# Two attention layers on one core: the last head summed by TensorE alone, and layer 1's maxima from 64-row halves of the array

## The chip, the cores and the metric

One NeuronCore of a Trainium2 chip runs the whole program. The metric is device time in microseconds (us), the median of the runs shown.

## The reference

`x` is 8 images of 512 channels by 1024 pixels. Layer 0 is group norm, then attention with 8 heads of 64 channels, a projection and the residual; layer 1 is attention with one head of 64 channels for queries and keys (the same projection for both) and 512 for values. Cut to what matters:

```python
xn = group_norm(x, norm_w, norm_b)
q, k, v = split(einsum('bchw,oc->bohw', xn, qkv_w))
attn = softmax(einsum('bct,bcs->bts', q * scale, k * scale))
h = einsum('bts,bcs->bct', attn, v)
x = einsum('bchw,oc->bohw', h, proj_w) + proj_b + x
# layer 1
q = k = einsum('dc,bcn->bdn', Wq, x) + bq
energy = einsum('bdn,bdm->bnm', q, k)
out = einsum('bcj,bij->bci', Wv x + bv, softmax(energy))
x = gamma * out + x
```

## The kernel before

Every float is split into a high part (rounded to the type that TensorE reads at full speed, `fp32r`) and a low part (the rest), and a product is high x high + high x low + low x high: three matmuls (`product`, L1420 to L1422). `hh`, `xh`, `eh` are high parts, `hl`, `xl`, `el` low ones. Each matmul streams 512 columns.

The loop over images runs on all engines, tied by semaphores; the order on each engine is written out by hand. In an image, layer 0 goes head by head (`h` 0 to 7), a head in 8 tiles (`j` 0 to 7); a tile is two blocks of 128 keys against 512 queries, tiles 0 to 3 for the first half of the queries (`n` = 0), 4 to 7 for the second. For tile `i`: `head_scores` (L1478, L1479, four matmuls) fills bank pair `s0` or `s1`, ScalarE writes `exp` rounded into `eh` (L853) and exact in place (L856), VectorE writes the difference `el` (L1175). TensorE adds into two banks of `acc`: `head_pv_hi` (L1540) multiplies `eh` with [v high, v low] into the first, 128 rows; `head_pv_lo` (L1556) multiplies `el` with [v high, ones] into the second. So the high x low term and the high x high term stand in separate rows and are added later, and the denominators need the sum of `eh` as well: GpSimdE adds most of the `eh` tiles up (L709, L712), ScalarE and GpSimdE split the sum (`high_sum` L892, `low_sum` L718), and TensorE multiplies it with ones (`head_summed`, L1566, L1568); `head_sums` (L1528) does so directly for tiles that GpSimdE leaves. At each half of a head ScalarE copies the first bank (`copy_a`, L902) and the second (`copy_b`) out before TensorE goes on.

Heads 0 to 6 are then merged, scaled and split by GpSimdE and ScalarE (`merge_head`, `scale_head`, `head_hi` L925, `low_head` L750), and `place_head` on the SP queue (L567) moves the parts to the rows from which the projection reads them. The last head (`LAST` = 7) is finished in place, in `PIECES` of 256 queries: `add_b`, `add_rest`, `invert_piece` (L1210), `normalise_piece`, `tail_hi_piece`, `low_piece`. `project_last` with `p` = 3 (heads 6 and 7) waits for both. The list `TAIL` gives the order of the last projection matmuls.

Then layer 1: `project_g` (queries and keys), the values `v1`, and among them the maxima, which the softmax subtracts: `max_part` (L1472) computes two matmuls for each of 8 tiles of queries, one for each half of the keys, over all 128 rows: rows 0 to 63 of `k_hl` hold the high parts of the keys and rows 64 to 127 the low ones, and `q_hh` holds the high parts of the queries in both halves. VectorE takes the maxima (L1118, L1120). The stationary operand there is every fourth column of `q_hh`.

Of the kernel before, what the change touches and what calls it, by code (L numbers as in the profile page):

```python
# [8 lines left out]
P = 128  # L9
# [53 lines left out]
PIECES = tuple((n, slice(i * HALF // 2, (i + 1) * HALF // 2)) for n in range(NH) for i in range(2))  # L63
# [105 lines left out]
DVE_LINKS = 5  # L169
PIECE_LINKS = 2  # L170

UNITS = NH * HEADS - 1


def summed_tiles(h, n):

    return QT - 2 if (h, n) == (LAST, 1) else QT - 1


def steps_before(i):  # L180

    tiles = [divmod(t, QT) for t in range(min(i, HEADS * ST))]
    return sum(1 + (t > 0) for unit, t in tiles if t < summed_tiles(*divmod(unit, NH)))
# [31 lines left out]
def attention_kernel(nc, x, wqk, wv, wv1, wp, wq1, pb, norm_w, norm_b, bv1, bq1, gamma, group, out):  # L215
    with ExitStack() as ctx:
# [14 lines left out]
        with ExitStack() as shared:  # L231
# [60 lines left out]
        tail_scaled = [sem(f"tail_scaled{n}") for n in range(NH)]  # L292
        tail_inverse, tail_hi, tail_lo, tail_end_lo = (
            sem(n) for n in ("tail_inverse", "tail_hi", "tail_lo", "tail_end_lo")
# [10 lines left out]
        wp2_loaded, wp2_read, tail_rest = sem("wp2_loaded"), sem("wp2_read"), sem("tail_rest")  # L305
        h_added, h_scaled, h_hi, h_lo, h_in = (sem(n) for n in ("h_added", "h_scaled", "h_hi", "h_lo", "h_in"))
        tail_added, tail_a = sem("tail_added"), sem("tail_a")
# [33 lines left out]
        def ones_after(h):  # L341

            return block[:, 0 : P if h == LAST else D + 2]

        def sum_of(h, n):

            return hf[:, half(1)] if n and h < LAST else e_add[:]
# [65 lines left out]
        def _(sp):  # L413
# [157 lines left out]
            def image(b, image_x, image_out, next_x):  # L571
                for h in range(HEADS):
# [10 lines left out]
                    if h == LAST:  # L583
                        wait_filled(b, LAST_PROJECT)
                        load_wv1(0)
                        place_head(b, h - 2)
# [4 lines left out]
                    if h == LAST:  # L591
                        load_wp(3)
# [25 lines left out]
                    if h == LAST:  # L618
                        place_head(b, LAST - 1)
                        sp.wait_ge(wp1_read, b + 1)  # L620
                        load_wv1(1)
# [50 lines left out]
        def _(pool):  # L672
# [22 lines left out]
            def image(b, last):  # L695
# [9 lines left out]
                def add_tile(h, j):  # L705
                    pool.wait_ge(e_hi, b * TILES + h * ST + j + 1)
                    e, total = eh[j % 2], sum_of(h, j // QT)
# [6 lines left out]
                def low_sum(h, n):  # L714
                    unit = (b * HEADS + h) * NH + n
                    pool.wait_ge(add_hi, unit + 1)
                    pool.wait_ge(b_filled, unit)
                    nc.gpsimd.tensor_tensor(e_low[:], sum_of(h, n), e_high[:].bitcast(F32), ALU.subtract).then_inc(add_lo, 1)  # L718
                    pool.wait_ge(add_lo, unit + 1)
# [11 lines left out]

                def add_rest():

                    pool.wait_ge(tail_rest, NH * b + 1)
                    c = half(1)
                    nc.gpsimd.tensor_tensor(hf[D:P, c], hf[D:P, c], ha[D:P, half(0)], ALU.add).then_inc(tail_rest, 1)
                    pool.wait_ge(tail_rest, NH * b + 2)
# [17 lines left out]
                for h in range(HEADS):  # L755
# [4 lines left out]
                    if h == LAST:  # L760
                        low_head(h - 2)
                    add_tile(h, 2)
                    if 1 < h < LAST:
                        low_head(h - 2)
                    if h:
                        merge_head(h - 1)
                    if h == LAST:
                        low_sum(h, 0)
                    add_tile(h, QT)
                    if h < LAST:  # L770
                        low_sum(h, 0)
                    else:
                        scale_head(h - 1)
                    add_tile(h, QT + 1)
                    if 0 < h < LAST:
                        scale_head(h - 1)
                    if h < LAST:
                        add_tile(h, QT + 2)
                add_rest()
                low_sum(LAST, 1)  # L780
                low_head(LAST - 1)
                assert steps[0] == ADD_STEPS, steps
                r = rows_of(LAST)

                def scale_piece(i):
                    c = tail_columns(i)
                    pool.wait_ge(tail_inverse, b * 2 + i + 1)
                    nc.gpsimd.tensor_tensor(hf[r, c], hf[r, c], ha[r, PIECES[i][1]], ALU.mult).then_inc(tail_scaled[0], 1)
                    pool.wait_ge(tail_scaled[0], b * 2 + i + 1)

                def low_piece(i):
# [4 lines left out]

                scale_piece(0)
                scale_piece(1)
                for i in range(3):
                    low_piece(i)  # L800
# [19 lines left out]
        def _(act):  # L820
# [66 lines left out]
            def image(b, last):  # L887
                def high_sum(h, n):
                    unit = (b * HEADS + h) * NH + n
                    act.wait_ge(e_added, b * ADD_STEPS + steps_before(h * ST + (n + 1) * QT))  # L890
                    act.wait_ge(b_filled, unit)
                    nc.scalar.activation(e_high[:], sum_of(h, n), ACT.Copy).then_inc(add_hi, 1)  # L892
# [11 lines left out]
                def copy_b(h, n):  # L904
                    act.wait_ge(b_filled, (b * HEADS + h) * NH + n + 1)
                    ps = bank["acc"][:, half(1)]
                    if h == LAST:

                        act.wait_ge(add_lo, (b * HEADS + LAST) * NH)
                        nc.scalar.activation(hf[0:D, half(1)], ps[D:P, :], ACT.Copy).then_inc(b_taken, 1)  # L910
                    elif n == 0:
# [15 lines left out]
                def tail_hi_piece(i):  # L927
                    act.wait_ge(tail_scaled[i // 2], b * 2 + i % 2 + 1)
# [3 lines left out]
                for h in range(HEADS):  # L932
                    for j in range(ST):
# [5 lines left out]
                        if j == QT - 1 or (j == ST - 1 and h < LAST):  # L939
                            copy_a(h, j // QT)  # L940
                        if j == QT - 1:
                            high_sum(h, 0)
                        if j == (ST - 2 if h == LAST else ST - 1):
                            high_sum(h, 1)
# [4 lines left out]
                        if j == QT:  # L949
# [9 lines left out]
                head_hi(LAST - 1)  # L959
                act.wait_ge(hi_done, 1 + b * TILES + HEADS * ST)  # L960
                act.wait_ge(h_scaled, (b + 1) * LAST)
                nc.scalar.activation(ha[D:P, half(1)], bank["acc"][0:D, half(0)], ACT.Copy).then_inc(tail_a, 1)
                tail_hi_piece(0)
                tail_hi_piece(1)
                tail_hi_piece(2)
                mid_hi_part(0, 0)
                mid_hi_part(1, 0)
                tail_hi_piece(3)
# [62 lines left out]
        def _(dve):  # L1031
# [123 lines left out]
            def image(b, last):  # L1155
# [41 lines left out]
                def add_b():  # L1197

                    dve.wait_ge(b_filled, (b * HEADS + LAST) * NH + 1)
                    dve.wait_ge(a_taken, (b + 1) * UNITS)  # L1200

                    dve.wait_ge(add_lo, (b * HEADS + LAST) * NH)
                    nc.vector.tensor_tensor(
                        hf[D:P, half(1)], bank["acc"][0:D, half(1)], ha[0:D, half(0)], ALU.add
                    ).then_inc(tail_rest, 1)

                def invert_piece(i):
                    dve.wait_ge(b_taken, (b + 1) * UNITS)
                    dve.wait_ge(tail_rest, NH * (b + 1))
                    nc.vector.reciprocal(ha[D:P, PIECES[i][1]], hf[0:D, tail_columns(i)]).then_inc(tail_inverse, 1)  # L1210

                def piece_link(ins):
# [576 lines left out]
```

## Time and profile before

| | us |
|---|---|
| median of 3 runs (2935.88 to 2936.36) | 2936.21 |
| the profiled execution | 2934.3 |
| its span | 2932.5 |
| TensorE busy | 2808.5 |
| VectorE busy | 2173.7 |
| ScalarE busy | 1717.7 |
| GpSimdE busy | 1424.9 |

The granted TensorE clock is 0.991 of full speed over the span. The busy time of TensorE is a union of overlapping matmuls, so it is a share of time in which at least one was under way, not of the array's peak. The third image is used for all timelines; its last head begins at about 988 us and its layer 1 at 1034 us.

### The profile page before, as it was taken

What the parts mean: (1) busy time and instruction counts of PE and PEld (TensorE: products, weight loads), DVE (VectorE), ACT (ScalarE), POOL (GpSimd) and SP (SyncE); (2) the same over time, 40 slices, a digit from 0 to 9 for tenths busy, and PEclk for the clock granted to TensorE, in tenths of its full rate; (3) what the DMA queues carried; (4) which work ended last, traced back from release to release, by engine and by line L of the source; (5) the groups of instructions that cost most, each with busy time, mean ns of one, the idle gap of its engine ahead of it and who ended that gap; (6) DMA issues with size and microseconds to landing.
All of it is one profiled execution on the core that took longest, in us unless ns stands there. A gap on an engine that the chain in (4) does not pass through costs nothing.

```text
span 2932.5 us, 36045 instructions
## 1 busy us (share of the span) xinstructions
PE 2808.5 (96%) x11664; PEld 2174.4 (74%) x11664; DVE 2173.7 (74%) x3438; ACT 1717.7 (59%) x2275; POOL 1424.9 (49%) x1119
## 2 busy tenths in 40 slices
PE   5999999999999999998999989999999998999987
PEld 4777787767877677776777768777687776777766
DVE  5787767877688776887768877688776887768875
ACT  3677437764377643776437764377544775457743
POOL 2577116770267702776037750377513774137731
PEclk9999999999999999999999999999999999999999
DMA  8343223432244322443124431344313543135320
GB/s 307 104 118 102 80 72 104 110 96 80 72 118 105 93 72 78 126 105 87 65 79 130 116 91 45 96 126 104 106 44 85 139 100 94 44 90 137 89 58 29
DMA packets 170970, 285.54 MB, mean 97 GB/s; under 512 B 71200, under 2 KB 71328, under 8 KB 167328
## 3 DMA queue, kind: packets, MB, share of 16 engines
q1 hardware_dynamic: 170784, 283.25, 34.4%
q8 instruction: 94, 1.54, 0.2%
q14 instruction: 92, 0.75, 0.1%
HBM read 135.08 MB, written 28.02 MB: 56 GB/s over the span
## 4 chain that ended last, share of the span: by engine, by line
PE 87%; DMA 3%; POOL 3%; DVE 2%; issue 2%; SPq 2%; ACT 2%; POOLq 0%; ACTq 0%; DVEq 0%
PE ps_s L1478 10%; PE ps_s L1479 8%; PE ps_misc L1472 8%; PE ps_acc L1540 7%; PE ps_acc L1556 7%; PE ps_misc L1420 7%; PE ps_misc L1422 6%; PE ps_misc L1421 6%; PE ps_s L1420 4%; PE ps_s L1421 4%; PE ps_s L1422 4%; PE ps_acc L1709 2%; PE ps_misc L1709 2%; PE ps_acc L1700 2%; PE ps_acc L1699 2%; PE ps_misc L1699 2%
## 5 line engine op out<-in xcount | busy, mean ns | idle before, releaser
L853 ACT ACTIVATE eh<-ps_s 128x1024 fp32r<-128x1024 f32 (+1 forms) x640 | 602.2, 941 | 587.3 <-PE ps_s L1479 543.7
L1120 DVE TENSOR_REDUCE mx_half<-ps_misc 128x1 f32<-128x512 f32 x992 | 681.1, 690 | 298.6 <-PE ps_misc L1472 274.2
L1175 DVE TENSOR_TENSOR el<-ps_s,eh 128x512 fp32r<-128x512 f32 x1024 | 693.8, 681 | 56.9 <-ACT ps_s L856 55.4
L856 ACT ACTIVATE ps_s<-ps_s 128x1024 f32<-128x1024 f32 (+1 forms) x640 | 598.7, 936 | 0.0
L1540 PE MATMUL ps_acc<-eh,v_all 128*128 128x512 f32 x1024 | 399.0, 399 | 18.8 <-ACT ha L902 18.8
L712 POOL TENSOR_TENSOR e_add<-e_add,eh 128x512 f32<-128x512 f32 x272 | 350.9, 1290 | 97.5 <-ACT eh L853 85.6
L1478 PE MATMUL ps_s<-q_hh,k_hl 128*128 128x512 f32 x896 | 374.4, 418 | 13.2 <-DVE el L1175 5.6
L1479 PE MATMUL ps_s<-q_lm,k_h 65*128 65x512 f32 x896 | 358.1, 400 | 0.0
L1556 PE MATMUL ps_acc<-el,v_all 128*66 128x512 f32 (+1 forms) x1024 | 323.7, 397 | 7.5 <-DVE el L1175 7.5
L712 POOL TENSOR_TENSOR hf<-hf,eh 128x512 f32<-128x512 f32 x224 | 289.1, 1291 | 35.3 <-ACT eh L853 22.7
L709 POOL TENSOR_TENSOR e_add<-eh 128x512 f32<-128x512 f32 x72 | 93.1, 1293 | 430.7 <-ACT eh L853 430.1
L1472 PE MATMUL ps_misc<-k_hl,q_hh 128*128 128x512 f32 x736 | 289.7, 402 | 0.0
L842 ACT ACTIVATE v_all<-ps_s 128x512 fp32r<-128x512 f32 x128 | 76.7, 599 | 313.1 <-PE ps_s L1422 313.1
L1472 PEld LDWEIGHTS ps_misc<-k_hl,q_hh 128*128 128x128 f32 x736 | 224.6, 309 | 40.7 <-issue 2.8
L1420 PE MATMUL ps_misc<-xh,w_qk 128*128 128x512 f32 x576 | 236.6, 411 | 12.6 <-DVE xl L1085 9.4
L1478 PEld LDWEIGHTS ps_s<-q_hh,k_hl 128*128 128x128 f32 x896 | 170.9, 191 | 86.2 <-DVE el L1175 35.3
L1540 PEld LDWEIGHTS ps_acc<-eh,v_all 128*128 128x128 f32 x1024 | 195.1, 191 | 52.9 <-ACT ha L902 22.3
L1422 PE MATMUL ps_misc<-xh,w_qk 128*128 128x512 f32 x576 | 227.3, 395 | 0.0
L1421 PE MATMUL ps_misc<-xl,w_qk 128*128 128x512 f32 x576 | 227.3, 395 | 0.0
L682 POOL TENSOR_TENSOR gm<-gm 128x4 f32<-128x4 f32 x8 | 8.2, 1020 | 436.1 <-DVE gm L1073 436.1
L1556 PEld LDWEIGHTS ps_acc<-el,v_all 128*66 128x66 f32 (+1 forms) x1024 | 146.0, 144 | 80.7 <-DVE el L1175 10.9
L812 POOL TENSOR_TENSOR x_mid<-hl_f,x_mid 128x512 f32<-128x512 f32 x32 | 54.3, 1709 | 305.3 <-DVE hl_f L1320 305.3
(177 smaller groups left out, 5724.9 us busy)
## 6 DMA issues: line engine op xcount, KB each, us to landing
w_qk<-qk_hl SPq DMA_DIRECT2D x70, 512.0 KB, 4.3
w_v<-v_hl SPq DMA_DIRECT2D x22, 1024.0 KB, 5.4
x_in<-in_x SPq DMA_DIRECT2D x8, 2048.0 KB, 8.3
x_mid<-in_x SPq DMA_DIRECT2D x8, 2048.0 KB, 11.4
out<-x_mid SPq DMA_DIRECT2D x16, 1024.0 KB, 4.5
ha_other<-ha SPq DMA_DIRECT2D x112, 128.0 KB, 2.6
ha<-rden_row SPq DMA_DIRECT2D x112, 128.0 KB, 3.0
k_hl<-q_hh SPq DMA_DIRECT2D x96, 128.0 KB, 2.3
```

What stands on the lines that cost most here:

```text
L712: added(nc.gpsimd.tensor_tensor(total, total, e[:, half(a)].bitcast(F32), ALU.add))
L853: nc.scalar.activation(eh[i % 2][:, 0:width], src, ACT.Exp, scale=scale).then_inc(e_hi, 1)
L856: nc.scalar.activation(src, src, ACT.Exp, scale=scale).then_inc(e_full, 1)
L1120: drain(nc.vector.reduce_max(mx_half[h % 2][:, t, n : n + 1], misc(pair), AX_X), what)
L1175: low = nc.vector.tensor_tensor(el[i % 2][:, c], bank[S[j % 2]][:, c], eh[i % 2][:, c].bitcast(F32), ALU.subtract)
L1420: nc.tensor.matmul(ps, w_high, m_high, start=start, stop=False)
L1421: nc.tensor.matmul(ps, w_high, m_low, start=False, stop=False)
L1472: last = nc.tensor.matmul(ps, q_hh[s][:, queries], k_hl[s][:, half(n)], start=True, stop=True)
L1478: nc.tensor.matmul(ps, k_hl[s][:, keys], q_hh[s][:, half(n)], start=True, stop=False)
L1479: return nc.tensor.matmul(ps, k_h1[h % 2][0 : D + 1, keys], q_lm[s][0 : D + 1, half(n)], start=False, stop=True)
L1540: last = nc.tensor.matmul(a_bank, head_high_v(h, key), eh[i % 2][:, half(a)], start=t == 0 and a == 0, stop=t == QT - 1 and a == 1)
L1556: last = nc.tensor.matmul(b_bank[0 : w.shape[1], :], w, el[i % 2][:, half(a)], start=t == 0 and a == 0, stop=False)
```

## The change

Four parts. (1) In the last head TensorE sums everything: for each block of keys [v high, ones] x `eh` (128 columns of weights), v low x `eh` (64 columns, into rows 0 to 63 of the same bank) and [v high, ones] x `el` go into one bank for each half of the queries. GpSimdE's sums, `head_sums`, `head_summed`, the copies and the additions of this head are gone. (2) The first half of its queries is normalised in four pieces of 128 while tiles 4 to 7 run. (3) Head 6 (and each earlier one) is rounded one head sooner, at tile 6 of the next head (`head_hi(h - 1)`), and SP's `load_wp(3)`, `load_wv1(0)` and `place_head` change places. (4) Layer 1's maxima take the high parts alone: the first half of the keys is contracted over rows 0 to 63, the second over rows 64 to 127, each into its own bank.

```diff
-PIECES = tuple((n, slice(i * HALF // 2, (i + 1) * HALF // 2)) for n in range(NH) for i in range(2))
+FIRST_PIECES = 4
+PIECES = tuple(
+    (n, slice(i * HALF // pieces, (i + 1) * HALF // pieces)) for n, pieces in enumerate((FIRST_PIECES, 2)) for i in range(pieces)
+)
...
-UNITS = NH * HEADS - 1
+UNITS = NH * LAST
...
-    return QT - 2 if (h, n) == (LAST, 1) else QT - 1
+    return QT - 1 if h < LAST else 0
...
+        def last_v_low(j):
+
+            return v_all[:, v_start(j, LAST) : v_start(j, LAST) + D]
...
-                        if h > 1 and j == 1:
-                            head_hi(h - 2)
+                        if h == LAST and j > QT:
+                            tail_hi_piece(j - QT - 1)
+                        if h and j == ST - 2:
+                            head_hi(h - 1)
...
                 def normalise_piece(i):
...
+                    r, c = rows_of(LAST), tail_columns(i)
+                    ps = bank["acc"][:, half(n)]
...
+                    link(nc.vector.reciprocal(hf[r, c], ps[D:P, piece]))
+                    nc.vector.tensor_tensor(hf[r, c], ps[0:D, piece], hf[r, c], ALU.mult).then_inc(
+                        drained["acc"] if i == len(PIECES) - 1 else tail_scaled, 1
+                    )
...
-                        if h == LAST and j >= QT + 2:
-                            invert_piece(j - QT - 2)
+                        if h == LAST and j >= QT:
+                            if j == QT:
+                                dve.wait_ge(pv_done, 1 + b * TILES + LAST * ST + QT)
+                            normalise_piece(j - QT)
...
-                    last = nc.tensor.matmul(ps, q_hh[s][:, queries], k_hl[s][:, half(n)], start=True, stop=True)
+                    if h < HEADS:
+                        last = nc.tensor.matmul(ps, q_hh[s][:, queries], k_hl[s][:, half(n)], start=True, stop=True)
+                    else:
+
+                        rows = rows_of(n)
+                        last = nc.tensor.matmul(
+                            ps, q_hh[s][rows, queries], (k_hl, q_hh)[n][s][rows, half(n)], start=True, stop=True
+                        )
...
+                def last_pv_hi(j, a):
+
+                    i = LAST * ST + j
+                    if (j, a) == (0, 0):
+                        pe.wait_ge(a_taken, (b + 1) * UNITS)
+                    if (j, a) == (QT, 0):
+                        pe.wait_ge(b_taken, (b + 1) * UNITS)
+                    if a == 0:
+                        pe.wait_ge(e_hi, b * TILES + i + 1)
+                    key, n = key_tiles(j)[a]
+                    ps, moving = bank["acc"][:, half(n)], eh[i % 2][:, half(a)]
+                    nc.tensor.matmul(ps, head_low_v(LAST, key), moving, start=key == 0, stop=False)
+                    last = nc.tensor.matmul(ps[0:D, :], last_v_low(key), moving, start=False, stop=False)
+                    if a:
+                        last.then_inc(hi_done, 1)
+
+                def last_pv_lo(j):
+                    i = LAST * ST + j
+                    wait_drained(b, ("s", LAST, j))
+                    for a, (key, n) in enumerate(key_tiles(j)):
+                        last = nc.tensor.matmul(
+                            bank["acc"][:, half(n)], head_low_v(LAST, key), el[i % 2][:, half(a)],
+                            start=False, stop=key == ST - 1,
+                        )
+                    last.then_inc(pv_done, 1)
```

The program of before holds 11,650 matmuls, that of the change 11,698. Of the latter 128 have 64 columns of weights (16 in each image) and 128 have 64 rows (16 in each image, half of them in rows 64 to 127); all matmuls of before take more than 64 of both, and use the array as 128 x 128.

On TensorE, the third tile of the last head (first the scores of the next tile, then this tile's `eh`, then the `el` of the one ahead) stands before as

```order
L1478 MATMUL ps_s1<-q_hh1,k_hl1 128x512
L1479 MATMUL ps_s1<-q_lm1,k_h11 128x512
L1478 MATMUL ps_s1<-q_hh1,k_hl1 128x512
L1479 MATMUL ps_s1<-q_lm1,k_h11 128x512
L1540 MATMUL ps_acc<-eh0,v_all 128x512 x2
L1556 MATMUL ps_acc<-el1,v_all 128x512 x2
```

and now as

```order
L1432 MATMUL ps_s1<-q_hh1,k_hl1 128x512
L1433 MATMUL ps_s1<-q_lm1,k_h11 128x512
L1432 MATMUL ps_s1<-q_hh1,k_hl1 128x512
L1433 MATMUL ps_s1<-q_lm1,k_h11 128x512
L1510 MATMUL ps_acc<-eh0,v_all 128x512
L1511 MATMUL ps_acc<-eh0,v_all 64x512
L1510 MATMUL ps_acc<-eh0,v_all 128x512
L1511 MATMUL ps_acc<-eh0,v_all 64x512
L1519 MATMUL ps_acc<-el1,v_all 128x512 x2
```

Each tile has two matmuls more, each with 64 columns of weights and a full one on either side.

On ScalarE, the end of the last head: before, `head_high` of head 6 (L925) stands behind the last tile's exponentials and the last `e_high`:

```order
L853 ACTIVATE eh1<-ps_s1 128x1024
L856 ACTIVATE ps_s1<-ps_s1 128x1024
L892 ACTIVATE e_high<-e_add 128x512
L925 ACTIVATE head_high<-hf 128x512
L962 ACTIVATE ha<-ps_acc 64x512
```

Now it stands (L897) behind the last tile's exponentials and the second piece of the last head:

```order
L829 ACTIVATE eh1<-ps_s1 128x1024
L832 ACTIVATE ps_s1<-ps_s1 128x1024
L905 ACTIVATE k_hl0<-hf 64x128
L897 ACTIVATE head_high<-hf 128x512
L905 ACTIVATE k_hl0<-hf 64x128 x2
L905 ACTIVATE k_hl0<-hf 64x256
```

It keeps its place behind the exponentials of tile 7; only `e_high` ahead of it is exchanged for a piece of 128 queries.

## Rows read from the trace of the kernel before

**Rows 1.** The page of the profile: span, busy time, the chain that ended last.

```profile
span 2932.5 us, 36045 instructions
...
PE 2808.5 (96%) x11664; PEld 2174.4 (74%) x11664; DVE 2173.7 (74%) x3438; ACT 1717.7 (59%) x2275; POOL 1424.9 (49%) x1119
...
PE 87%; DMA 3%; POOL 3%; DVE 2%; issue 2%; SPq 2%; ACT 2%; POOLq 0%; ACTq 0%; DVEq 0%
```

**Rows 2.** Groups by line and form; busy us, mean ns of one | idle before.

```profile
L1540 PE MATMUL ps_acc<-eh,v_all 128*128 128x512 f32 x1024 | 399.0, 399 | 18.8 <-ACT ha L902 18.8
...
L1540 PEld LDWEIGHTS ps_acc<-eh,v_all 128*128 128x128 f32 x1024 | 195.1, 191 | 52.9 <-ACT ha L902 22.3
...
L1556 PEld LDWEIGHTS ps_acc<-el,v_all 128*66 128x66 f32 x896 | 122.0, 136 | 62.6
...
L1472 PEld LDWEIGHTS ps_misc<-k_hl,q_hh 128*128 128x128 f32 x736 | 224.6, 309 | 40.7 <-issue 2.8 <-DVE mx_half L1120 0.3
```

**Rows 3.** TensorE's timeline, last head of the third image; start, duration, idle before.

```profile
990.94 0.42 PE L1478 MATMUL ps_s<-q_hh,k_hl 128*128 128x512 f32 x1
...
997.61 0.62 PE L1556 MATMUL ps_acc<-el,v_all 128*128 128x512 f32 x2
998.95 0.50 PE L1478 MATMUL ps_s<-q_hh,k_hl 128*128 128x512 f32 x1 [0.71 <-DVE el L1175]
...
1002.14 0.40 PE L1479 MATMUL ps_s<-q_lm,k_h 65*128 65x512 f32 x1
1004.88 0.73 PE L1540 MATMUL ps_acc<-eh,v_all 128*128 128x512 f32 x2 [2.33 <-ACT ha L902]
...
1005.91 0.40 PE L1566 MATMUL ps_acc<-e_high,block 128*128 128x512 f32 x1
1006.82 0.80 PE L1568 MATMUL ps_acc<-e_low,block 128*128 128x512 f32 x1 [0.51 <-POOL e_low L718]
1007.41 0.63 PE L1478 MATMUL ps_s<-q_hh,k_hl 128*128 128x512 f32 x1
1007.84 0.63 PE L1479 MATMUL ps_s<-q_lm,k_h 65*128 65x512 f32 x1
...
1012.10 0.63 PE L1478 MATMUL ps_s<-q_hh,k_hl 128*128 128x512 f32 x1
```

**Rows 4.** Windows of the same stretch: length, busy us, granted clock, DMA share, GB/s.

```profile
990.90:1006.00 15.10, 12.06 (x50) 8.62 (x49) 8.57 (x15) 11.71 (x16) 10.95 (x10) 1.00 0.56 158
1006.20:1013.00 6.80, 6.29 (x16) 4.85 (x16) 3.26 (x5) 3.50 (x5) 5.07 (x5) 0.50 0.40 116
```

**Rows 5.** ScalarE, GpSimdE and VectorE timelines of the same head.

```profile
1002.37 1.02 ACT L853 ACTIVATE eh<-ps_s 128x1024 fp32r<-128x1024 f32 x1 [2.43 <-POOL e_add L712]
...
1004.24 0.59 ACT L902 ACTIVATE ha<-ps_acc 128x512 f32<-128x512 f32 x1
...
1013.72 1.03 ACT L853 ACTIVATE eh<-ps_s 128x1024 fp32r<-128x1024 f32 x1 [2.42 <-PE ps_s L1479]
1014.64 1.02 ACT L856 ACTIVATE ps_s<-ps_s 128x1024 f32<-128x1024 f32 x1
...
1016.10 0.62 ACT L925 ACTIVATE head_high<-hf 128x512 fp32r<-128x512 f32 x1
...
1017.71 1.28 POOL L750 TENSOR_TENSOR head_low<-hf,head_high 128x512 fp32r<-128x512 f32 x1
...
1004.35 1.29 DVE L1175 TENSOR_TENSOR el<-ps_s,eh 128x512 fp32r<-128x512 f32 x2 [3.08 <-ACT ps_s L856]
...
1015.07 1.75 DVE L1210 RECIPROCAL ha<-hf 64x256 f32<-64x256 f32 x1 [2.45 <-POOL hf L736]
```

**Rows 6.** TensorE's timeline behind the last head, to layer 1.

```profile
1023.26 0.47 PE L1420 MATMUL ps_misc<-k_hl,q_lm 128*128 128x512 f32 x1 [1.82 <-DMA q_hh<-head_low]
1023.57 0.40 PE L1421 MATMUL ps_misc<-q_hh,q_lm 128*128 128x512 f32 x1
...
1032.65 0.39 PE L1422 MATMUL ps_s<-k_hl,q_lm 128*128 128x512 f32 x1
1033.69 0.47 PE L1420 MATMUL ps_misc<-xh,w_qk 128*128 128x512 f32 x1 [0.65 <-issue]
```

**Rows 7.** TensorE's timeline in layer 1's maxima, same image.

```profile
1055.10 0.40 PE L1422 MATMUL ps_s<-w_v,xl 128*128 128x512 f32 x1
1055.33 0.63 PE L1472 MATMUL ps_acc<-k_hl,q_hh 128*128 128x512 f32 x2
1055.80 0.96 PE L1472 MATMUL ps_misc<-k_hl,q_hh 128*128 128x512 f32 x2
1056.60 0.39 PE L1420 MATMUL ps_s<-w_v,xh 128*128 128x512 f32 x1
...
1058.03 0.85 PE L1472 MATMUL ps_acc<-k_hl,q_hh 128*128 128x512 f32 x2
1058.72 0.39 PE L1420 MATMUL ps_s<-w_v,xh 128*128 128x512 f32 x1
```

More of the change, by code:

```diff
@@ L168, with summed_tiles @@
 START_LINKS = 5
-DVE_LINKS = 5
-PIECE_LINKS = 2
-UNITS = NH * HEADS - 1
-def summed_tiles(h, n):
-    return QT - 2 if (h, n) == (LAST, 1) else QT - 1
+DVE_LINKS = 5 + len(PIECES)
+UNITS = NH * LAST
+def summed_tiles(h):
+    return QT - 1 if h < LAST else 0
 def steps_before(i):
     tiles = [divmod(t, QT) for t in range(min(i, HEADS * ST))]
-    return sum(1 + (t > 0) for unit, t in tiles if t < summed_tiles(*divmod(unit, NH)))
+    return sum(1 + (t > 0) for unit, t in tiles if t < summed_tiles(unit // NH))
 ADD_STEPS = steps_before(HEADS * ST)
@@ L291, in attention_kernel @@
         g_hi, max_ready, row_back = sem("g_hi"), sem("max_ready"), [sem(f"row_back{n}") for n in range(NH)]
-        tail_scaled = [sem(f"tail_scaled{n}") for n in range(NH)]
-        tail_inverse, tail_hi, tail_lo, tail_end_lo = (
-            sem(n) for n in ("tail_inverse", "tail_hi", "tail_lo", "tail_end_lo")
+        tail_scaled, tail_hi, tail_lo, tail_end_lo = (
+            sem(n) for n in ("tail_scaled", "tail_hi", "tail_lo", "tail_end_lo")
         )
@@ L339, in head_low_v, with sum_of @@
             return v_all[:, start : start + (P if h == LAST else D + 2)]
[L341 to L347, printed above, removed]
+        def last_v_low(j):
+            return v_all[:, v_start(j, LAST) : v_start(j, LAST) + D]
+        ones_after = block[:, 0 : D + 2]
+        def sum_of(n):
+            return hf[:, half(1)] if n else e_add[:]
         def den_row(h):
@@ L583, in image @@
                     if h == LAST:
+                        place_head(b, h - 2)
                         wait_filled(b, LAST_PROJECT)
-                        load_wv1(0)
-                        place_head(b, h - 2)
+                        load_wp(3)
                     if h:
@@ L619, in image @@
                         place_head(b, LAST - 1)
+                        load_wv1(0)
                         sp.wait_ge(wp1_read, b + 1)
@@ L753, in low_head @@
                     pool.wait_ge(h_lo, done + 1)
-                for h in range(HEADS):
+                for h in range(LAST):
                     add_tile(h, 0)
@@ L938, in image @@
                             head_exp_full(i + 1)
-                        if j == QT - 1 or (j == ST - 1 and h < LAST):
+                        if h < LAST and j % QT == QT - 1:
                             copy_a(h, j // QT)
[L941 to L944, printed above, removed]
+                            high_sum(h, j // QT)
                         if split:
@@ L957, in mid_hi_part @@
                     nc.scalar.activation(xh[:, m, half(n)], x_mid[:, m, half(n)], ACT.Copy).then_inc(mid_hi, 1)
[L959 to L965, printed above, removed]
+                tail_hi_piece(FIRST_PIECES - 1)
+                tail_hi_piece(FIRST_PIECES)
                 mid_hi_part(0, 0)
                 mid_hi_part(1, 0)
-                tail_hi_piece(3)
+                tail_hi_piece(FIRST_PIECES + 1)
                 for m in range(2, KT):
@@ L1526, in head_sums @@
                     for a in range(2):
-                        w = ones_after(h)
-                        nc.tensor.matmul(b_bank[0 : w.shape[1], :], w, eh[i % 2][:, half(a)], start=False, stop=False)
+                        nc.tensor.matmul(b_bank[0 : D + 2, :], ones_after, eh[i % 2][:, half(a)], start=False, stop=False)
                 def head_pv_hi(h, j, a):
```

155 lines of the change are left out of this document (55 added, 100 removed).

## The prediction

> **What bounds the kernel now.** I read the page first: TensorE is busy for 96% of the span and makes up 87% of the chain that ended last; VectorE follows with 74% [rows 1]. So matmuls, and the places where TensorE waits, set the time. A matmul of 512 columns is shown with a mean of 0.40 us [rows 2], but they overlap: in a plain stretch one starts 0.23 us after the other (1055.10 to 1055.33, two in 0.47 to 1055.80) [rows 7]. That 0.23 is the price of a matmul where nothing waits. The load of its weights (0.19 us shown for 128 columns, 0.31 for the strided ones of the maxima, 0.14 for 66) [rows 2] lies under the matmul ahead. Where it can't, it costs: after a wait the second matmul starts 0.31 us behind the first (1023.26 to 1023.57), 0.08 more than usual [rows 6], and with strided weights 0.46 behind (0.85 for two, of which the last takes 0.39), 0.23 more [rows 7].
>
> Next I read TensorE's timeline through the last head of the third image. From the scores of tile 1 (990.94) to those of tile 7 (1012.10) it takes 21.2 us for 61 matmuls [rows 3], which would be 14.0 us at 0.23. The rest is in three places. One, 0.71 us idle for VectorE's `el`. Two, 2.33 us idle at tile 4 [rows 3]: ScalarE's copy of the bank stands behind exponentials that waited 2.43 us for GpSimdE's sums to free `eh` [rows 5]. Three, 0.51 us for `e_low` and then a half clock: from 1006.2 to 1013.0 the granted clock is 0.50, that is 1.2 GHz instead of 2.4, right behind those waits [rows 4], and matmuls start 0.43 apart (1007.41 to 1007.84) [rows 3]. Behind the loop TensorE waits 1.82 us for the DMA that places head 6 (1023.26), and layer 1 starts at 1033.69 [rows 6].
>
> **The last head, its waits.** The sums are gone, and with them waits two and three and the half clock. Wait one stays: it comes from exponentials and `el` alone, and ends at 998.95 [rows 3]. The matmuls from tile 1's scores to tile 7's are now 69 (8 more): 69 x 0.23 = 15.9 us, which puts tile 7's scores at 1006.8 instead of 1012.1. Can the others keep up with 2.3 us for a tile of ten matmuls? ScalarE needs 2 x 0.92 = 1.84 (1013.72 to 1014.64) [rows 5] and a small piece. VectorE needs 1.29 for `el` [rows 5], and from tile 4 a reciprocal of 128 queries and a multiplication; a reciprocal of 256 takes 1.75 [rows 5], so I estimate 0.9 and 0.3, in all 2.5. That is about level, a few tenths over four tiles; I leave it out.
>
> **What comes next in the tail.** `project_last` of heads 6 and 7 waits for both. Head 7's pieces come early now. Head 6 doesn't: `head_high` is still behind tile 7's exponentials. In the trace of before these begin 1.62 us after tile 7's scores (1012.10 to 1013.72) and end 3.5 us after them (1014.64 + 1.02) [rows 3, 5]; `head_high` 0.6 and GpSimdE's `head_low` 1.28 follow [rows 5]; from the end of `head_low` (1018.99) to the matmul that waited for the DMAs (1023.26) are 4.3 us [rows 5, 6]. With a piece of about 0.3 ahead of it the sum is 3.5 + 0.3 + 0.6 + 1.3 + 4.3 = 10.0 us, say 10.1. Before it was 11.2. TensorE's own work from tile 7's scores to that matmul is 33 matmuls, 7.6 us, so the DMA still ends the wait, at 1006.8 + 10.1 = 1016.9: 6.4 us earlier than 1023.26. From there to layer 1 are 10.4 us [rows 6], 42 matmuls and the residual additions, unchanged. So without any further cost the last head gives back 6.4 us an image.
>
> Nothing else moves in heads 1 to 6: at tile 6 of a head ScalarE is idle behind the exponentials, and 0.6 us for `head_high` fit there; if they didn't, the loop of a head would grow by some tenths. On SP, `place_head(5)`, `load_wp(3)` and `load_wv1(0)` change places, all with several us to spare; what would wait for SP's queue is `place_head(6)`, which is now ahead of `load_wv1(0)`.
>
> **What the new shapes cost.** This decides the sign. No matmul of before uses less than the full array, so no row shows a change between a full one and one with 64 columns or 64 rows. 66 columns (L1556) show nothing special. From below: a change costs nothing. From above: the matmul ahead must be finished, and the load can't start before; then each change costs 0.40 - 0.23 = 0.17 us [rows 2, 7] plus the load, in full 0.19 or 0.31 (0.14 for 64 columns). In between: finished, and the load exposed as far as after a wait, 0.08 for a plain load, 0.05 for 64 columns (by its length), 0.23 for a strided one [rows 2, 6, 7]. I take this middle one: an array with another partition of rows or columns is most like one that starts anew behind a wait, and those rows show what that costs.
>
> The Trainium skill, in "TensorEngine Tiling (Array Packing)", section Key Properties, says the same of the mechanism: changing the tiling mode, not just the tile, drains TensorE. No run so far shows it here; by that rule the changes are paid, without it the time would be that of the first rival.
>
> In the last head each of the 16 matmuls with 64 columns stands alone between full ones, so it costs two changes: 0.17 + 0.05 + 0.17 + 0.08 = about 0.45 us. Twelve lie ahead of tile 7's scores: 5.4 us, to 1012.2. Four lie behind, 1.8 us on top of 7.6, which the 10.1 us of head 6 cover. So that matmul comes at 1022.3: 1.0 us gained an image instead of 6.4.
>
> In layer 1 the 8 pairs make 7 groups, since two stand together (1055.33 and 1055.80) [rows 7]. A group costs 0.17 + 0.23 going in and 0.17 + 0.08 coming out, 0.65; 7 x 0.65 = 4.5 us. Some 0.7 of that was idle anyway, where VectorE's maxima hold TensorE (1055.80 to 1056.60 is 0.80 for two, 1058.03 to 1058.72 0.69) [rows 7]. That leaves 3.8 us. VectorE's work is the same. Two halves side by side give nothing here: the second's strided load takes as long as the first's matmul (0.31 shown, and two such matmuls without a wait start 0.23 apart) [rows 2, 7].
>
> Sum: 8 x (3.8 - 1.0) = +22 us. The profiled execution took 2934.3 us, its span 2932.5, and the median is 1.9 above it; so 2936.2 + 22 = 2958.
>
> **Rivals.** *The shapes are free* (faster). For it: nothing in the trace speaks against it; against it: nothing shows it. Then the last head gives 6.4 us an image, 51 us, and the maxima nothing: 2885. If the two halves of a pair also run side by side, the second of each costs nothing, 8 x 8 x 0.23 = 15 us more: 2870. It is so if a lone matmul with 64 columns starts 0.23 us behind the one ahead and the next 0.23 behind it. The skill's "TensorE: Matmul & The Clock Gate", Part 3, says that matmuls in different row groups run concurrently, some 4 ns apart; that is this branch, and it would give the 15 us.
>
> *A part of it* (faster): the array only runs empty, or only the load is exposed, about 0.1 us a change. Lone ones 0.2: 2.4 us, tile 7's scores at 1009.2, the waiting matmul at 1019.3, 4.0 gained; groups 7 x 0.23 = 1.6 lost. 8 x -2.4 = -19: 2917.
>
> *The whole load is exposed* (slower): 0.17 + 0.14 + 0.17 + 0.19 = 0.67 for a lone one, 8.0 us in the loop, tile 7's scores at 1014.8, TensorE's tail 7.6 + 2.7 = 10.3: 1.8 lost; groups about 0.9, 6.3 less 0.7. 8 x 7.4 = +59: 2995. The point at which gain becomes loss is about 0.17 us a change.
>
> *A new wait or the half clock* (slower): if the short gaps of the changes take the granted clock down in the last head, as the waits did at 1006.2, each window of 6.8 us costs 3.4 [rows 4], twice an image 54 us more: above 3000. Each gap is short, the one before it was 2.33 us; I give it little.
>
> *The change doesn't do what it says*: the DMA of head 6 came last before and still does; if its 4.3 us grew behind other transfers, the last head would gain less still. It is within the range.
>
> **The numbers.** The changes paid, 0.53. This case reaches from "finished" alone, 0.17 each (lone ones 0.34: 4.1 us in the loop, 2.3 gained an image; groups 7 x 0.34 less 0.7, 1.7 lost; 8 x -0.6 = -5 us, 2931) to the whole load, 2995; of the 0.53, 0.08 falls within 0.2%. Free, 0.26. A part, 0.13. Half clock or another wait, 0.08. 0.2% is 5.9 us, about what a measurement of this kernel can tell from no change. Faster: 0.26 + 0.13 = 0.39; same 0.08; slower 0.45 + 0.08 = 0.53. The likeliest case has 2931 to 2995 for itself. The range must take in the free case, so 2872 to 3000: out of it are side-by-side halves at best and the half clock.
>
> **What the profile of the change would show.** L1511 (64 columns): its start behind L1510, and the next start behind it; 0.23 each is free, together 0.45 more than that is paid at my price. Tile 7's scores: at 15.9 us behind tile 1's if free, 21.3 if paid. The wait for `head_low`'s DMA stays ahead of the first matmul with heads 6 and 7. No half clock in the last head. L1424: the starts of a pair (same time: side by side) and of the `w_v` matmul behind. The sum is wrong first of all if a change costs something else than 0.17 us and the exposed load; next if ScalarE or VectorE can't follow at 2.3 us a tile.

## The result: 41 us faster, where 22 us slower were forecast

The change takes 2894.85 us (median of 4 runs, 2891.39 to 2895.22), the kernel before 2936.28 beside it (2935.88 to 2939.32): a ratio of 0.9854, 95% interval 0.9837 to 0.9871. The forecast of 2958 lay on the wrong side; nearest was the rival "the shapes are free", 2885. The page of after answers to [rows 1]:

```profile
span 2893.4 us, 35901 instructions
...
PE 2813.9 (97%) x11712; PEld 2161.5 (75%) x11712; DVE 2168.3 (75%) x3454; ACT 1700.9 (59%) x2251; POOL 1302.3 (45%) x1031
...
PE 92%; DMA 2%; DVE 2%; issue 1%; SPq 1%; POOL 1%; ACT 1%; POOLq 0%; DVEq 0%; ACTq 0%
```

TensorE is busy for about as long (2813.9 us, before 2808.5) in a shorter span; the chain holds less of GpSimdE and of DMA. What went was waiting.

**The 64-column matmuls (L1511).** TensorE's timeline at tile 1 of the last head, third image; start, duration, idle before. It answers to [rows 3].

```profile
980.44 0.41 PE L1432 MATMUL ps_s<-q_hh,k_hl 128*128 128x512 f32 x1
...
981.40 0.40 PE L1510 MATMUL ps_acc<-eh,v_all 128*128 128x512 f32 x1
981.64 0.40 PE L1511 MATMUL ps_acc<-eh,v_all 128*64 128x512 f32 x1
981.88 0.39 PE L1420 MATMUL ps_misc<-k_hl,q_hh 128*128 128x512 f32 x1
...
988.89 0.50 PE L1432 MATMUL ps_s<-q_hh,k_hl 128*128 128x512 f32 x1
...
996.65 0.39 PE L1432 MATMUL ps_s<-q_hh,k_hl 128*128 128x512 f32 x1
```

The 64-column one starts 0.24 us behind the full one, and the next full one 0.24 behind it: no price. Tile 7's scores come 16.2 us after tile 1's, where the sum without a price was 15.9 and mine was 21.3. The weight loads of the same place show why:

```profile
981.40 0.14 PEld L1511 LDWEIGHTS ps_acc<-eh,v_all 128*64 128x64 f32 x1
981.64 0.31 PEld L1420 LDWEIGHTS ps_misc<-k_hl,q_hh 128*128 128x128 f32 x1
```

Each load starts together with the matmul ahead (that of L1511 at 981.40, for its matmul at 981.64; the next at 981.64, for 981.88), so all of it lies under work.

**The tail.** The same timeline behind the last head, answering to [rows 6], and two stretches of it (length, busy us of PE, PEld, DVE, ACT and POOL, granted clock, DMA share, GB/s), answering to [rows 4]:

```profile
1004.03 0.39 PE L1369 MATMUL ps_s<-x_r,xl 128*128 128x512 f32 x1
1006.45 0.55 PE L1367 MATMUL ps_misc<-k_hl,q_lm 128*128 128x512 f32 x1 [2.04 <-DMA q_hh<-head_low]
1006.79 0.63 PE L1368 MATMUL ps_misc<-q_hh,q_lm 128*128 128x512 f32 x1
1007.22 0.63 PE L1369 MATMUL ps_misc<-k_hl,q_lm 128*128 128x512 f32 x1
...
1017.70 0.39 PE L1367 MATMUL ps_misc<-xh,w_qk 128*128 128x512 f32 x1
```

```profile
980.40:996.60 16.20, 16.20 (x70) 12.20 (x70) 11.55 (x20) 13.34 (x16) 4.32 (x4) 1.00 0.39 99
1006.84:1010.20 3.36, 3.36 (x10) 2.62 (x9) 1.70 (x3) 0.94 (x2) 0.00 (x0) 0.51 0.93 375
```

The loop runs at the full clock. The wait for `head_low`'s DMA ends 9.8 us after tile 7's scores (10.1 forecast, 11.2 before). Right behind it the granted clock is at the lower level, 1.2 GHz, for 3.4 us, matmuls 0.43 apart (1006.79 to 1007.22). This half clock stands there in six of the eight images. Layer 1 so starts 11.25 us behind that matmul instead of 10.4; in the first two images, which have the wait too (2.4 and 2.0 us) but no half clock, it starts 9.99 and 9.98 us behind it.

**The 64-row maxima (L1424).** TensorE's timeline around a lone query tile of layer 1, and its weight loads, answering to [rows 7]:

```profile
1029.71 0.39 PE L1369 MATMUL ps_s<-w_v,xl 128*128 128x512 f32 x1
1030.03 0.62 PE L1424 MATMUL ps_misc<-k_hl,q_hh 64*128 64x512 f32 x1
1030.04 0.62 PE L1424 MATMUL ps_misc<-q_hh 64*128 64x512 f32 x1
1030.58 0.50 PE L1367 MATMUL ps_s<-w_v,xh 128*128 128x512 f32 x1
1030.92 0.39 PE L1368 MATMUL ps_s<-w_v,xh 128*128 128x512 f32 x1
```

```profile
1029.49 0.19 PEld L1369 LDWEIGHTS ps_s<-w_v,xl 128*128 128x128 f32 x1
1030.03 0.31 PEld L1424 LDWEIGHTS ps_misc<-k_hl,q_hh 64*128 64x128 f32 x1 [0.35 <-issue]
1030.04 0.31 PEld L1424 LDWEIGHTS ps_misc<-q_hh 64*128 64x128 f32 x1
1030.58 0.19 PEld L1367 LDWEIGHTS ps_s<-w_v,xh 128*128 128x128 f32 x1 [0.24 <-issue]
```

Here three things stand together. The two matmuls of a pair, one for each half of the keys, run side by side (0.01 us apart). No load is ahead of its matmul at the change: none starts between 1029.49 and 1030.03, and again none until 1030.58, with "issue" as the only releaser. And the matmuls stand 0.32, 0.55 and 0.34 us apart. A group below is the matmuls of one or more such query tiles, and its time goes from the last full matmul ahead to the second one behind: here 1.21 us (1029.71 to 1030.92). The full array takes 0.93 for the same (below).

### The profile page after: what moved, and what is told of

The parts are those of the page before. It is cut to its first block, busy times and chain, and to the rows that moved or that the text cites. A ratio compares the mean times of both kernels' runs of the same rounds, so it can differ in the third digit from the quotient of the medians.

```text
span 2893.4 us, 35901 instructions
## 1 busy us (share of the span) xinstructions
PE 2813.9 (97%) x11712; PEld 2161.5 (75%) x11712; DVE 2168.3 (75%) x3454; ACT 1700.9 (59%) x2251; POOL 1302.3 (45%) x1031
## 4 chain that ended last, share of the span: by engine, by line
PE 92%; DMA 2%; DVE 2%; issue 1%; SPq 1%; POOL 1%; ACT 1%; POOLq 0%; DVEq 0%; ACTq 0%
PE ps_s L1432 11%; PE ps_s L1433 9%; PE ps_misc L1420 8%; PE ps_acc L1493 7%; PE ps_acc L1533 7%; PE ps_misc L1367 7%; PE ps_misc L1369 6%; PE ps_misc L1368 6%; PE ps_s L1367 4%; PE ps_s L1368 4%; PE ps_s L1369 4%; PE ps_acc L1694 2%; PE ps_misc L1694 2%; PE ps_acc L1685 2%; PE ps_acc L1684 2%; PE ps_misc L1684 2%
## 5 line engine op out<-in xcount | busy, mean ns | idle before, releaser
L1144 DVE TENSOR_TENSOR el<-ps_s,eh 128x512 fp32r<-128x512 f32 x1024 | 693.8, 682 | 32.1 <-ACT ps_s L832 31.3
L1493 PE MATMUL ps_acc<-eh,v_all 128*128 128x512 f32 x896 | 354.8, 396 | 0.0
L714 POOL TENSOR_TENSOR e_add<-e_add,eh 128x512 f32<-128x512 f32 x224 | 288.6, 1288 | 91.2 <-ACT eh L829 82.1
L1533 PE MATMUL ps_acc<-el,v_all 128*66 128x512 f32 x896 | 279.3, 393 | 0.0
L1420 PE MATMUL ps_misc<-k_hl,q_hh 128*128 128x512 f32 x672 | 269.4, 403 | 0.0
L1420 PEld LDWEIGHTS ps_misc<-k_hl,q_hh 128*128 128x128 f32 x672 | 207.2, 309 | 39.8 <-issue 2.8
L1367 PE MATMUL ps_s<-w_v,xh 128*128 128x512 f32 x512 | 206.4, 403 | 0.0
L711 POOL TENSOR_TENSOR e_add<-eh 128x512 f32<-128x512 f32 x56 | 72.4, 1292 | 285.8 <-ACT eh L829 285.6
L1368 PE MATMUL ps_s<-w_v,xh 128*128 128x512 f32 x512 | 200.2, 391 | 0.0
L1369 PE MATMUL ps_s<-w_v,xl 128*128 128x512 f32 x512 | 200.0, 391 | 0.0
```

Source lines behind the costliest of these rows:

```text
L714: added(nc.gpsimd.tensor_tensor(total, total, e[:, half(a)].bitcast(F32), ALU.add))
L1144: low = nc.vector.tensor_tensor(el[i % 2][:, c], bank[S[j % 2]][:, c], eh[i % 2][:, c].bitcast(F32), ALU.subtract)
L1367: nc.tensor.matmul(ps, w_high, m_high, start=start, stop=False)
L1368: nc.tensor.matmul(ps, w_high, m_low, start=False, stop=False)
L1369: return nc.tensor.matmul(ps, w_low, m_high, start=False, stop=stop)
L1420: last = nc.tensor.matmul(ps, q_hh[s][:, queries], k_hl[s][:, half(n)], start=True, stop=True)
```

## The experiments

All ran beside the kernel before, whose medians there were 2937.54 us for the first four, 2936.64 for the next four and 2938.46 for the last two. A difference of a few us between kernels that did not run together is no surer than these are alike.

**The last head alone.** The change, with maxima over the full array:

```
-    rows = rows_of(n)
-    matmul(ps, q_hh[s][rows, queries], (k_hl, q_hh)[n][s][rows, half(n)], ...)
+    matmul(ps, q_hh[s][:, queries], k_hl[s][:, half(n)], ...)
```

> The change without its fourth part: layer 1's maxima over the full array as before. Theory A (the 64-column matmuls are free, the whole gain is the last head's, and the 64-row maxima cost time): the trace of the change has a lone group of maxima 1.21 us long where before it was 0.92, five such groups and two others, about 1.4 us an image more; so this kernel is 11 us below the change, near 2884, ratio to before about 0.982. Theory B (the maxima gain, their halves run side by side and save 0.23 us a pair): this kernel is 10 to 15 us above the change, near 2908. The first wait for the DMA of head 6 stays at about 2.2 us.

2880.5 us, ratio 0.9804 (0.979 to 0.9817): 14 us faster than the whole change. TensorE's timeline at the same group, and at the last one:

```profile
1025.45 0.40 PE L1369 MATMUL ps_s<-w_v,xl 128*128 128x512 f32 x1
1025.68 0.63 PE L1419 MATMUL ps_misc<-k_hl,q_hh 128*128 128x512 f32 x2
...
1026.38 0.40 PE L1368 MATMUL ps_s<-w_v,xh 128*128 128x512 f32 x1
...
1037.03 0.39 PE L1369 MATMUL ps_s<-w_v,xl 128*128 128x512 f32 x1
1037.65 0.85 PE L1419 MATMUL ps_acc<-k_hl,q_hh 128*128 128x512 f32 x2 [0.24 <-DVE mx_half L1087]
1038.34 0.39 PE L1367 MATMUL ps_s<-w_v,xh 128*128 128x512 f32 x1
```

A lone group takes 0.93 us, so halving it costs 0.28. This kernel has the half clock behind the wait for head 6 in three images only. From tile 7's exponentials to layer 1's first take 50.1 us without it and 51.25 with it, in the change 51.5 and 52.7: a half clock costs 1.2, the maxima 1.4 an image. 8 x 1.4 + 3 x 1.2 = 15, and the spans are 14.6 apart.

Half the clock for 3.4 us would by estimate cost half of it, 1.7 us, and only 1.2 show. Part of the difference shows where layer 1 starts:

```profile
1012.75 0.39 PE L1369 MATMUL ps_s<-k_hl,q_lm 128*128 128x512 f32 x1
1013.33 0.47 PE L1367 MATMUL ps_misc<-xh,w_qk 128*128 128x512 f32 x1 [0.20 <-issue]
```

In this image, without the half clock, layer 1's first matmul starts 0.58 us behind the one ahead; in the third image of the change, with it, no later than usual (1017.48 to 1017.70). TensorE comes there 1.2 us later and no longer has to wait.

**The maxima alone.** The kernel before, with part 4 of the change and nothing else.

> The kernel before with the fourth part alone: the maxima from 64-row halves. Theory A: 11 us above before, 2947, ratio 1.004; a lone group 1.21 us. Theory B: 10 to 15 us below before. By my forecast (0.65 us a group) it would be 30 us above, 2966.

2950.82 us (2947.89 to 2953.87), ratio 1.0047 (1.0033 to 1.0061): this part alone makes the kernel slower. A lone group shows the same starts as in the change (0.32, 0.00, 0.55, 0.34).

**Both halves in the same rows.** The change, the second half of the keys contracted over rows 0 to 63 too, so that the shape stays and only the side-by-side goes:

```
-    rows = rows_of(n)
-    ... (k_hl, q_hh)[n][s][rows, half(n)] ...
+    rows = slice(0, D)
+    ... k_hl[s][rows, half(n)] ...
```

> The change with both matmuls of a pair over rows 0 to 63 (the same products), so that they can't run side by side. If the array's change of shape costs the same as in the change and side by side saves one matmul, a lone group grows by 0.23 us, 8 pairs by 1.8 us an image, 15 us in all: 2910. If the pair's cost is in the two strided loads one after the other, which both kernels have, the time stays within 3 us of the change.

2902.94 us (2901.73 to 2905.98), ratio 0.9882 (0.9869 to 0.9896), 8 above the change. TensorE's timeline at the lone group:

```profile
1030.97 0.39 PE L1369 MATMUL ps_s<-w_v,xl 128*128 128x512 f32 x1
1031.29 0.85 PE L1424 MATMUL ps_misc<-k_hl,q_hh 64*128 64x512 f32 x2
1032.08 0.50 PE L1367 MATMUL ps_s<-w_v,xh 128*128 128x512 f32 x1
1032.41 0.40 PE L1368 MATMUL ps_s<-w_v,xh 128*128 128x512 f32 x1
```

It takes 1.44 us. So without the side-by-side, 64 rows cost a lone group 0.51 (1.44 - 0.93): 0.09 on the way in (0.32 instead of 0.23), 0.23 between its two matmuls, which stand 0.46 apart (0.85 less 0.39), and 0.10 twice on the way out. The 0.46 is also what two full matmuls with these strided weights take where the first had to wait [rows 7]. The side-by-side gives back 0.23 (1.44 - 1.21): the second matmul costs nothing, but the way out is 0.55 instead of 0.33. An image takes 1.5 us longer from tile 7's exponentials to layer 1's (53.0 against 51.5 without the half clock), 12 us in all. Five of the six half clocks of the change are missing here, 6 us, which leaves 6; the two spans are 6.3 apart.

**Head 6 a tile earlier.** The kernel with the last head alone, `head_hi(6)` at tile 5 of the last head instead of tile 6:

```
-    if h and j == ST - 2:
+    if h and j == (ST - 3 if h == LAST else ST - 2):
```

> The last head alone as in e1_last_head_only, and head 6 rounded at tile 5 of the last head instead of tile 6, one exponential pair sooner. In the trace of the change GpSimdE has head 6 scaled at 997.5 and ScalarE rounds it at 1000.1 only; TensorE then idles 2.2 us for the DMA, and the clock is halved for 3.4 us right behind. If this order is what holds the tail, head 6 is placed 2 us sooner, the wait shrinks to some tenths and the half clock goes: 2.1 + 1.6 us an image, 30 us below e1_last_head_only, near 2855. If the wait is the DMA queue's or the pieces' of head 7, nothing moves.

2860.38 us (2858.38 to 2860.72), ratio 0.9735 (0.9721 to 0.9748), 20 less than without it. TensorE's timeline at the former wait, and ScalarE's:

```profile
996.07 0.39 PE L1369 MATMUL ps_s<-x_r,xl 128*128 128x512 f32 x1
996.30 0.39 PE L1367 MATMUL ps_misc<-k_hl,q_lm 128*128 128x512 f32 x1
```

```profile
989.33 0.63 ACT L897 ACTIVATE head_high<-hf 128x512 fp32r<-128x512 f32 x1 [0.25 <-POOL hf L737]
989.87 1.01 ACT L829 ACTIVATE eh<-ps_s 128x1024 fp32r<-128x1024 f32 x1
```

The wait is gone (in one image 0.4 us of it is left), and no half clock follows it in any image. From tile 7's exponentials to layer 1's it is 3.0 us shorter an image. But `head_high` now stands ahead of tile 7's exponentials (0.25 idle for GpSimdE's `hf`, and its own time), so on ScalarE they come 0.5 us later behind tile 1's; TensorE's loop is as long as before (16.3 us). 8 x 2.5 = 20.

**66 columns instead of 64.**

```
-    return v_all[:, v_start(j, LAST) : v_start(j, LAST) + D]
+    return v_all[:, v_start(j, LAST) : v_start(j, LAST) + D + 2]
...
-    last = nc.tensor.matmul(ps[0:D, :], last_v_low(key), moving, ...)
+    last = nc.tensor.matmul(ps[0 : D + 2, :], last_v_low(key), moving, ...)
```

> The changed kernel, with 66 columns of weights (the two columns of ones too) instead of 64 in the matmul of the low parts of v, so that it no longer is of the 64-column shape. The two denominators of the last head then get the high part of the exponentials twice, which changes the output. Theory A (a 64-column matmul costs nothing: in the changed kernel it starts 0.23 us behind the full one, and the next 0.23 us behind it): the same time as the changed kernel, 2895 us, within 0.2%, and tile 1's to tile 7's scores of the last head again 16.2 us. Rival B (the 64-column shape still costs something that the starts hide, as a drain ahead of each full matmul): of the 16 such matmuls in an image each gives back 0.1 us or more, 8 x 1.6 = 13 us, 2882 or less.

2895.63 us (2893.89 to 2897.17), the time of the change; its intervals, 0.9845 to 0.9872 and 0.9837 to 0.9871, cover each other. A cost of 0.1 us a matmul, 13 us in all, would have shown: none is hidden in the 64-column shape.

**Maxima in groups of two.** The change, the order of layer 1 written so that two query tiles follow each other (`("v1a", 3), ("v1b", 3), ("max", HEADS, 2), ("max", HEADS, 3)`, and so on):

> The changed kernel with layer 1's maxima in four groups of two query tiles instead of six alone, one of two and the last. Theory A (what costs is going to 64-row matmuls and back, once a group: from the last full matmul to the second full one behind them 1.21 us against 0.92 for a lone tile, 1.47 against 1.40 for two tiles): 0.29 x 5 + 0.07 + about 0 for the last is 1.5 us an image now, 0.07 x 4 = 0.3 then; 8 x 1.2 = 10 us less, 2885 us. Rival B (each pair costs the same, however it is grouped): no change, 2895. Rival C (two tiles behind each other wait for banks of PSUM, since ScalarE and VectorE have less time between): each of four groups waits some 0.5 us, 8 x 2 = 16 us more, less what A gives, 2901.

2878.39 us (2875.24 to 2879.99), 16 less than the change, more than theory A's 10. A group of two in TensorE's timeline:

```profile
1028.34 0.39 PE L1369 MATMUL ps_s<-w_v,xl 128*128 128x512 f32 x1
1028.66 0.62 PE L1424 MATMUL ps_misc<-k_hl,q_hh 64*128 64x512 f32 x1
1028.66 0.62 PE L1424 MATMUL ps_misc<-q_hh 64*128 64x512 f32 x1
1029.12 0.40 PE L1424 MATMUL ps_acc<-k_hl,q_hh 64*128 64x512 f32 x1
...
1029.45 0.50 PE L1367 MATMUL ps_s<-w_v,xh 128*128 128x512 f32 x1
1029.78 0.40 PE L1368 MATMUL ps_s<-w_v,xh 128*128 128x512 f32 x1
```

It takes 1.44 us. What I had left out is the last group of the change: it stands at 1042.79 to 1044.23, 1.44 us for one tile, of which 0.16 is idle for VectorE's `mx_half`. That is 0.5 us an image more to win, 4 in all, and one half clock less.

**The same order over the full array**, the control:

> The same order, maxima in four groups of two, with the maxima over the full array as before the change (the change's last head kept): the control of the run beside it. Theory A: the order alone gives nothing, 2880.5 us as the kernel with the change's last head alone; the run in twos with halves side by side is then 8 x 0.3 = 2 us or so above it. Rival C (waits for banks): above 2885, and the other one by as much.

2872.52 us (2871.74 to 2874.43), 8 less than with the order of the change, where I expected none. Its group takes 1.40 us:

```profile
1025.24 0.40 PE L1369 MATMUL ps_s<-w_v,xl 128*128 128x512 f32 x1
1025.47 0.63 PE L1419 MATMUL ps_misc<-k_hl,q_hh 128*128 128x512 f32 x2
1025.94 0.63 PE L1419 MATMUL ps_acc<-k_hl,q_hh 128*128 128x512 f32 x2
...
1026.64 0.39 PE L1368 MATMUL ps_s<-w_v,xh 128*128 128x512 f32 x1
```

The last group's wait (0.62 us in at 1037.65 and 0.46 for its second matmul, 0.6 more than usual in all) is gone, 5 us, and so are three half clocks, 3.5. In twos, then, halving costs 0.04 a group; of the 6 us between this kernel and the one in halves (7.5 between the spans), 1.3 are that, and the rest the half clock, which that one has in five images and this one in none.

**Plain weight loads.** The order in twos with halves, the queries that are loaded as weights side by side in memory (and layer 1's exponentials scaled by 0.01 instead of 1.0, since each maximum is now that of another query):

```
-    ps, q_hh[s][rows, queries], (k_hl, q_hh)[n][s][rows, half(n)], ...
+    ps, q_hh[s][rows, t * P : (t + 1) * P], (k_hl, q_hh)[n][s][rows, half(n)], ...
```

> The kernel with the maxima in twos, where the queries that are loaded as weights stand side by side in memory and not at every fourth place (so each maximum is that of another query, and the scale of layer 1's exponentials is 0.01 so that they stay finite: the output is changed). Theory A (in a pair side by side the two weight loads, 0.31 us each at every fourth place against 0.19 side by side in memory, are what lasts): pair behind pair takes less than the 0.47 us of now, down to 0.25, and 4 x 8 x 0.2 = 6 us go, 2879 us if the run in twos takes 2885. Rival B (the load's stride does not matter, the 0.47 us are the drain between the pairs): as the run in twos, within 2 us.

2870.27 us (2869.66 to 2872.61), 8 less than with strided loads. The shape and the order are the same:

```profile
1023.19 0.39 PE L1369 MATMUL ps_s<-w_v,xl 128*128 128x512 f32 x1
1023.50 0.49 PE L1424 MATMUL ps_misc<-k_hl,q_hh 64*128 64x512 f32 x1
1023.51 0.49 PE L1424 MATMUL ps_misc<-q_hh 64*128 64x512 f32 x1
1023.84 0.39 PE L1424 MATMUL ps_acc<-k_hl,q_hh 64*128 64x512 f32 x1
...
1024.50 0.39 PE L1368 MATMUL ps_s<-w_v,xh 128*128 128x512 f32 x1
```

Pair behind pair is 0.33 us apart instead of 0.46, with loads of 0.18 instead of 0.31: there theory A holds, though not down to its 0.25, and the stride is what lasts. 4 x 8 x 0.13 = 4 us; four half clocks fewer make the rest. The group takes 1.31 us, 0.09 less than over the full array with strided loads (1.40): the one place here where halved maxima are the cheaper ones.

**Both gains together.** Full array in twos with head 6 a tile earlier, and the same in halves:

> The change's last head, its head 6 handed over a tile earlier, and layer 1's maxima over the full array in four groups of two. The two gains lie in different stretches (20 us ahead of layer 1's start, 8 us behind it), so they add: 2872.5 - 20 = 2852 us. Rival (they share a wait: an earlier layer 1 only moves the wait of the groups to a transfer): 2858 to 2860, no better than the early hand-over alone.

> The same with the maxima halved and side by side, still in twos. Without the half clock that stood behind the wait for head 6 (gone with the wait), only the change of shape is left between this and the run beside it: from the last full matmul to the second full one behind a group 1.77 us against 1.63, so 4 x 0.04 to 4 x 0.14 us an image, 8 x 0.16 to 8 x 0.56 = 1 to 4.5 us above the other, 2855. Rival (in the kernel as changed they were 6 us apart for another reason than the half clock): 2858 again.

2854.93 us (2852.61 to 2856.41), ratio 0.9712 (0.9699 to 0.9726), and 2855.48 (2854.71 to 2857.14), ratio 0.9718 (0.9705 to 0.9731). The two gains all but add: 17.6 less than 2872.5. Neither kernel has a half clock there, and they can't be told apart; the lower end of my expectation, 4 x 0.04 us an image, is the one that the groups above give (1.44 against 1.40 us; no row shows the 1.77 and 1.63 of its text). This is the fastest version here, 40 us under the change; the halved maxima give it nothing.

## Why the prediction was wrong

**The last head, its waits**: right for waits two and three, which went with their half clock. Wait one was to stay, but 69 x 0.23 has no term for it. Before, the matmul behind it started 0.9 us late (998.95, where 0.46 behind the pair at 997.61 would be 998.07); now it and the next are 0.2 late in all (988.89). That it was missing from the sum did so little harm is luck: 15.9 us forecast without a price, 16.2 measured, of which the remaining 0.1 is matmuls 0.23 to 0.24 apart. VectorE's pieces, left out of the sum, cost no more than this either.

**What comes next in the tail**: right up to the wait (10.1 us forecast, 9.8 measured; `head_high` stood behind tile 7's exponentials, as ScalarE's timeline shows, answering to [rows 5]):

```profile
998.71 1.02 ACT L832 ACTIVATE ps_s<-ps_s 128x1024 f32<-128x1024 f32 x1
...
1000.08 0.63 ACT L897 ACTIVATE head_high<-hf 128x512 fp32r<-128x512 f32 x1
```

The matmul with head 6 came 6.3 us earlier against tile 1's scores (26.0 us after them, before 32.3); the free case had 6.4. "No half clock in the last head" holds for the loop, but I had not looked behind the wait that I let stand: there the half clock took 1.2 back. Forecast were 10.4 us to layer 1; without the half clock they are 9.98, with it 11.25, 0.8 more than forecast.

**What the new shapes cost**: this step failed. The term of 0.45 us for a lone 64-column matmul, 5.4 us an image, measured 0.01: with 66 columns instead of 64 the time is the same. I had treated "another partition of rows or columns" as one thing, started anew like after a wait. The trace separates them: with 64 columns the next weights still load under the matmul ahead, with 64 rows no load starts ahead of its matmul, on the way in and on the way out.

For the rows the price was nearly right: 0.65 us a group forecast (0.40 in, 0.25 out), 0.51 measured in the run in the same rows (0.32 up to the second matmul, 0.20 out). Wrong was that "two halves side by side give nothing". The pair's loads and matmuls start within 0.01 us of each other, and a group gets 0.23 back. The strided load, my reason, does last longest, but between pairs (0.46 against 0.33), not within one. So the maxima cost 1.3 us in the third image (32.1 us from the start of layer 1's `w_qk` matmuls to its first scores, before 30.8), 1.4 without the half clock, where I had 3.8.

The third image in one line: -4.95 us in the loop, -1.36 to the matmul with head 6, +0.82 to layer 1, +1.30 for the maxima: -4.2. The third image gained least: from tile 1's scores of the last head to the matmul with head 6 the images took 32.3 to 33.2 us before and take 26.0 to 26.4 now. From image to image the mean distance fell from 359.6 to 354.7; 8 x -4.9 = -39, which is the difference of the two spans.

The two errors had one sign: 5.4 us and 2.5 us an image too much cost. The first rival's 2885 is 10 us off, about the 11 us that the halved maxima cost. Its other two errors cancel by luck: over all images the matmul with head 6 came 6.6 us earlier instead of 6.4, and layer 1 started 0.2 us later behind it than before, where three images had a half clock there too. Of the rivals, "the shapes are free" was right in the columns, and its branch of halves side by side was right in what happens and wrong in what it gives, since the rows' price stands against it.

The Trainium skill, in "TensorEngine Tiling (Array Packing)", section Key Properties, has a change of tiling mode drain TensorE. The 64-row groups agree: 0.35 and 0.24 us without a load. Around the 64-column matmuls there is no gap at all, and the measurement decides: either they are no change of mode or the change costs nothing; the trace doesn't tell which. The Trainium skill's "TensorE: Matmul & The Clock Gate", Part 3, has matmuls in different row groups start some 4 ns apart. The rows agree within their last digit (0.01 us); against 0.46 us in the same rows that saves 0.45, of which 0.22 goes again on the way out (0.55 against 0.33).

**Left open**: why the half clock stands behind the wait for head 6 in six images of the change, and in five, three, one or none of its relatives. The wait is 2.0 to 2.7 us in all that have it. The three kernels without the wait have none, but the one in twos over the full array has the wait and none either. So the wait alone doesn't decide it, and 1 to 7 us between kernels hang on it. The number also seems to differ between executions of one kernel: the four of the change have mean granted clocks of 0.993 to 0.995, and the one with 0.995 is the fastest (2891.39 us against 2894.49 to 2895.22); one stretch of 3.4 us at half clock is 0.0006 of that mean. The counts above are those of the profiled executions. Parts 1 to 3 of the change were not run apart either: that the waits of the last head went with the sums is read from the traces.

## What to carry to other kernels

Price a new matmul shape by its dimension. Here 64 columns of weights between full matmuls were just another matmul; 64 rows put the load in the open on both sides, so collect such matmuls in groups before you halve them. With one pair between full matmuls and strided weights, two side by side didn't earn the change back. When a forecast lets a wait stand, look also at the clock behind it. And ask whether an edit of a line removes the wait instead: moving the rounding of head 6 a tile ahead gave 20 us here, half as much as the whole change.

## What the runs showed of the hardware

A matmul over 64 rows that streams 512 columns starts 0.32 us behind the last one over 128, where another over 128 starts 0.23 behind. Back to 128 rows it takes 0.55 us behind a lone pair side by side with strided loads, 0.33 behind a second pair or behind one in the same rows, and the next one 0.34. A matmul with 64 columns of weights, 128 rows, starts 0.24 us behind and ahead of full ones. A stretch of 3.4 us at 1.2 GHz behind a wait cost 1.2 us here, in part because layer 1's start had a wait of its own to lose.
